# ScalarE reorders two tiles by stepped reads and contiguous writes, in place of contiguous reads and stepped writes

**Trace summary.** The page is one execution under the profiler, slowest core; times in us unless marked ns, Lnnn a source line. Parts: engine busy times, 40 slices in busy tenths (PEclk is TensorE's granted clock), DMA queues, the critical chain, the costliest instruction groups (busy, mean ns, idle before and its releaser), DMA issues. The chain is left out here.

```text
span 1909.8 us, 33037 instructions
## 1 busy us (share of the span) xinstructions
PE 1554.8 (81%) x11629; PEld 1306.7 (68%) x11629; DVE 1208.4 (63%) x2552; ACT 859.0 (45%) x1451; POOL 762.1 (40%) x681
## 2 busy tenths in 40 slices
PE   1788778878778877887822699998999999479999
PEld 0466666767666766676722699998999999445554
DVE  2487887888788788788889523222555555753333
ACT  1555455555554645545304423221655555463333
POOL 2476676766666767666447400000500000421110
PEclk9799999999999999989955799999999999679999
DMA  8334334334333343345041300000000000312222
GB/s 150 67 67 89 67 67 89 67 71 85 67 82 75 69 84 70 75 81 120 1 102 30 133 1 2 2 1 1 1 1 0 0 0 0 132 26 62 61 60 56
DMA packets 349291, 105.70 MB, mean 55 GB/s; under 512 B 344818, under 2 KB 347890, under 8 KB 348914
## 3 DMA queue, kind: packets, MB, share of 16 engines
q1 hardware_dynamic: 324210, 97.81, 23.4%
q10 hardware_dynamic: 24960, 6.29, 1.9%
HBM read 85.20 MB, written 18.87 MB: 54 GB/s over the span
## 5 line engine op out<-in xcount | busy, mean ns | idle before, releaser
L359 POOL TENSOR_TENSOR wv<-wv 128x1024 f32<-128x1024 f32 (+2 forms) x192 | 278.7, 1452 | 294.2 <-DVE wv L637 284.2
L497 PEld LDWEIGHTS k_bank<-w_k,pixels 128*128 128x128 f32 x2048 | 267.1, 204 | 52.1 <-issue 51.2
L497 PE MATMUL k_bank<-w_k,pixels 128*128 128x128 f32 x2048 | 298.0, 292 | 1.3 <-DVE kq L594 1.3
L497 PE MATMUL v_bank<-w_v,pixels 128*128 128x128 f32 x2048 | 292.1, 290 | 2.4 <-DVE wv L637 2.4
L497 PEld LDWEIGHTS v_bank<-w_v,pixels 128*128 128x128 f32 x2048 | 271.7, 207 | 3.0 <-DVE wv L637 2.8
L386 ACT ACTIVATE pixels<-x_half 128x1024 f32<-128x1024 f32 x128 | 248.4, 2050 | 0.0
L594 DVE TENSOR_TENSOR kq<-k_bank,q 128x512 f32<-128x512 f32 x256 | 174.6, 682 | 72.0 <-PE k_bank L497 72.0
L637 DVE TENSOR_TENSOR wv<-v_bank,weight 128x512 f32<-128x512 f32 x256 | 175.0, 684 | 21.8 <-PE v_bank L497 21.7
L374 ACT ACTIVATE soft<-soft 128x256 f32<-128x256 f32 x64 | 23.6, 368 | 338.0 <-DVE soft L616 338.0
L952 DVE TENSOR_SCALAR qk<-qk_bank 128x256 f32<-128x256 f32 x192 | 72.6, 420 | 158.7 <-PE qk_bank L916 147.0
L927 PE MATMUL score_bank<-qk 128*128 128x128 f32 x768 | 169.9, 395 | 0.0
(11 more groups left out here) (189 smaller groups left out, 2960.7 us busy)
## 6 DMA issues: line engine op xcount, KB each, us to landing
x_half<-in_x SPq DMA_DIRECT2D x232, 256.0 KB, 4.4
x_half<-in_x ACTq DMA_DIRECT2D x24, 256.0 KB, 5.1
h_scratch<-tokens_buffer SPq DMA_DIRECT2D x3, 2048.0 KB, 20.4
tokens_buffer<-h_scratch SPq DMA_DIRECT2D x1, 6144.0 KB, 18.5
h_scratch<-tokens_buffer SPq DMA_DIRECT2D x1, 6144.0 KB, 15.9
res<-h_scratch SPq DMA_DIRECT2D x64, 96.0 KB, 2.1
out<-final SPq DMA_DIRECT2D x64, 96.0 KB, 1.8
qkvg<-in_L_attn_Wq SPq DMA_DIRECT2D x2, 64.0 KB, 3.0
```

Of the source, the lines that this page charges most:

```text
L359: pool.tensor_tensor(prod[:, 0:half], prod[:, 0:half], prod[:, half:2 * half], ALU.add).then_inc(agg_part, 1)
L497: last = pe.matmul(banks[i % 2][:, j, :], pixels[u % 3][:, i, j, :], weights[:], start=True, stop=True)
```

**Starting point.**

| what | before |
|---|---|
| median of 3 runs | 1916.05 us (1911.04 to 1917.41) |
| the profiled execution | 1911.49 us, span 1909.8 us |
| busy share of the span: PE, DVE, ACT, POOL | 81%, 63%, 45%, 40% |
| first and last start of a sort of pixels | 59.2 us, 945.8 us |
| the sort of the pixels, 128 x 1024 each | 128 instructions, 248.4 us |
| the move of the moments, 128 x 512 each | 32 instructions, 34.1 us |

**Reference program.**

```python
x = features.reshape(b, c, h, s, w, s)                       # s = 4
reduce_feats = x.mean((3, 5)).reshape(b, c, hw).transpose(0, 2, 1)
unf = x.transpose(0, 1, 2, 4, 3, 5).reshape(b, c, hw, n).transpose(0, 2, 3, 1)
q = _ln(reduce_feats, ln_q_w, ln_q_b) @ Wq.T
kv = _ln(unf, ln_kv_w, ln_kv_b) @ Wkv.T
attn = softmax(einsum('bhpd,bhpnd->bhpn', q * scale, k))
aggre = einsum('bhpn,bhpnd->bhpd', attn, v)
h = reduce_feats + aggre @ proj_w.T + proj_b
```

**Patch.** The views of source and target are exchanged: the target is now written in its own order, one element after the other, and the source is read with the innermost index at a step of four elements (16 bytes). The elements moved, their number, the instructions and the semaphores are the same.

```diff
 def sort_pixels(u):
     ...
     for part in range(2):
-        last = act.activation(pixels[u % 3][:, 2 * part:2 * part + 2].rearrange("p i j t -> p i t j"),
-                              x_half[u % X_RING][:, 2 * part:2 * part + 2, :].rearrange("p i (t j) -> p i t j", j=4),
+        last = act.activation(pixels[u % 3][:, 2 * part:2 * part + 2],
+                              x_half[u % X_RING][:, 2 * part:2 * part + 2, :].rearrange("p i (t j) -> p i j t", j=4),
                               ACT.Copy)
     last.then_inc(copied, 1)
 ...
 def move_moments(r):
     ...
-    act.activation(moments[:].rearrange("p j t -> p t j"), m_bank[:].rearrange("p (t j) -> p t j", j=4),
-                   ACT.Copy).then_inc(moments_ready, 1)
+    act.activation(moments[:], m_bank[:].rearrange("p (t j) -> p j t", j=4), ACT.Copy).then_inc(moments_ready, 1)
```

**Effect.** Run time went up by 1.3%.

The kernel became slower: 1939.04 us (median of 4 runs, 1938.18 to 1941.12) against 1915.42 us of the kernel before beside it, a ratio of 1.0128 (95% interval 1.0108 to 1.0148). The profiled execution of after has a span of 1937.8 us, 28.0 more than the 1909.8 of before. Nearly all of it lies in the local attention: its first sort starts at 60.2 us (before 59.2) and its last at 974.3 us (before 945.8), which makes 27.5 us. From line 420 on the lines of after stand one lower than those of before.

What follows compares the result with a forecast made beforehand. VectorE was taken to set the pace in the local attention, waiting in even steps for ScalarE. About 1.95 us over 32 pairs gives 62 us; less a few microseconds, 58 off 1916 gives 1858 us, range 1840 to 1908.

Steps and rivals of the forecast that it cites:

- Stepped reads as free: ScalarE's sort of the pixels: stepped reads add no time, so two sort instructions save 2.0 us per half.
- the second nanosecond per element: ScalarE's sort takes 2050 ns, in-order squares of the same pixels 1050 ns; the difference was put down to stepped writes.
- its weakest point: The evidence for free stepped reads, VectorE's reduction at L614 (0.42 us against 0.43 in order), is on PSUM, not ScalarE on SBUF.
- the whole sum: All of the forecast saving, 58 us off 1916, from the faster sort in even steps.
- they cost just the same: Case for ScalarE's sort: stepped reads also cost 2 ns per element and nothing moves; chance of within 0.3%: 0.15.
- The even step: VectorE waits for the squares of the means behind ScalarE's sort; about 1.95 us comes off per pair.
- The odd step: The sort hides behind the work of VectorE and TensorE, so no saving was counted.
- the 58 that were forecast: Whole kernel: 58 us off 1916, after a few microseconds go to other waits.
- the 62 that were counted: Even steps of the local attention: about 1.95 us off VectorE's wait, over 32 pairs 62 us.
- a few microseconds: Part of the even-step saving expected to go to waits that become the last ones; no exact size given.
- The moments: The shorter move of the moments is hidden behind other work; no saving was counted.

**Why the prediction was wrong.**

**The main cause.** The sort with stepped reads from SBUF and contiguous writes holds ScalarE longer than the sort with stepped writes: from its start to the start of the work behind it 4.03 us in place of 3.69 in even steps and 3.92 in place of 3.63 in odd ones. VectorE and TensorE wait for that work: of the 27.6 us by which VectorE's waits grew, 11.3 are a direct wait for ScalarE. With the sort changed alone the kernel took 1942.0 us (ratio to before 1.0157), with the move of the moments changed alone 1913.1 us (1.0006). With the squares of the means and the affine queries put ahead of the sort, the kernel took 1867.0 us with stepped reads and 1865.8 us with stepped writes: once nothing urgent stands behind the sort, the change costs nothing that shows.

**Stepped reads as free: the step that failed.** The prediction took the second nanosecond per element of the old sort for a price of stepped writes alone, and expected 1050 ns with stepped reads. They took 2101 ns, against 2050. That stepped writes have this price was right (in order, with the reordering left out, the sort took 1057 ns); that stepped reads have none was not. The evidence for free reads was a reduction of VectorE on PSUM; the instruction was ScalarE's, on SBUF. The prediction called this its weakest point and still gave the whole sum to it. The case "they cost just the same" was named, but priced at no change; the true price, 0.3 us per half more, was not in the range, which ended at 1908 us and left out even no change.

The Trainium skill, page Advanced Engine Details and Errata, section SBUF Cachelines, says that SBUF works in lines of 16 bytes and that at least two accesses have to fall on one line to hide the memory's latency. The runs agree: with a read step of 8 bytes, two elements to such a line, a sort instruction took 1150 ns, with 16 bytes, one to a line, 2101 ns, and in order 1057 ns.

**The even step.** That VectorE waits there for the squares of the means, and that these stand behind the sort, was right. The wait was 74.6 us in 32 pairs before, 2.33 us per pair; it should have fallen by 1.95 us per pair and rose to 85.8 us, 2.68 per pair, as the sort got longer by 0.34.

**The odd step.** The prediction counted nothing there because the sort was hidden. It was hidden with no slack: in the step that was read, the affine queries were ready at 428.03 us and TensorE took them at 428.08. The wait of VectorE for keys grew by 10.9 us and the one for values by 5.4, of a total growth of 27.6 us. Two things make these up. In odd steps that ran at TensorE's full granted clock (1.00, 2.4 GHz) the wait for the fourth keys, which stand behind the queries on TensorE, rose from a mean of 1.30 us to 1.65, near the 0.29 us by which the sort holds ScalarE longer there, and the waits for the third keys and values stayed at 0.46 and 0.20. In the others TensorE ran the third keys or values at least in part at the lower clock (0.50, 1.2 GHz), and these three waits sum to 3.5 us in both kernels, against 1.96 (before) and 2.31 (after) at the full clock. There were 9 such steps of 30 before and 17 after. An estimate from these means: the later queries cost about 7 us (0.35 us in the 21 steps at the full clock) and the eight further steps at the lower clock about 9.5 (1.19 us each), together about the 16.3 measured. Why more of them ran at the lower clock was not isolated; with the sort changed alone it was 17 of 30 too, with the move of the moments alone 9.

**The gain of a fast sort.** Even with a sort of 1057 ns (in order, the reordering left out) the kernel took 1880.1 us, 32.2 below the 1912.3 of before beside it, and not the 58 that were forecast. The wait for the squares of the means fell by 55.0 us, near the 62 that were counted; but the wait for the keys rose by 22.6, against "a few microseconds". In the odd step that was read TensorE was idle for 3.64 us, in place of 2.07, shortly ahead of the third keys and ran them at a granted clock of 0.50: 1.91 us for eight matmuls in place of 1.06.

**The moments.** That their move is hidden was right: it took 597 ns in place of 1066, and alone it changed nothing that shows (1913.1 us against 1912.3).

**What to carry to other kernels.**

What a stepped read cost ScalarE here hung on the memory and on the size of the step; find a row with the same engine and memory before trusting a transposed view to be free on one side. A shorter step helps only where it still gives the order that is wanted: the step of 8 bytes did part of the reordering. When an instruction on an engine with idle time can't be made shorter, look at what stands behind it in that engine's order: moving the awaited work ahead of the sort gave 47 us (1914.1 to 1867.0), more than the 32.2 us that a sort twice as fast gave. A wait that is "just hidden" has to be read for its slack in both directions before it is counted as nothing.

**What the runs showed of the hardware that was not expected.**

- ScalarE, float32, 128 x 1024 from SBUF to SBUF: 1057 ns in order, 1150 ns with reads at a step of 8 bytes, 2101 ns with reads at a step of 16 bytes, 2050 ns with ordered reads and writes at a step of 512 bytes.
- The same engine reading PSUM at the same step of 16 bytes paid nothing for it: 597 ns for 128 x 512, as much as a move of 128 x 512 from PSUM in order elsewhere in the kernel before (L1079, 597 ns). With ordered reads and writes to SBUF at a step of 512 bytes it had taken 1066 ns.
- TensorE's granted clock was 0.50 behind an idle time of 3.64 us, and a group of eight 128 x 128 matmuls took 1.91 us in place of 1.06. Not each such idle time did it: of 14 odd steps of the kernel before with over 3.5 us idle shortly ahead of the third keys 5 kept the full clock (1.00) through the third keys and values, while 7 of the changed kernel were at the lower one behind about 2.0 us.
- What the lower clock cost depended on its place: in the kernel before a group of 1.94 us at the start of the odd step held up nobody, but at the third keys of an odd step, in the kernel with the sort in order, a group of 1.91 us made VectorE wait 1.73 us, where it waited 0.46 at the full clock.
